# State additions of a gated delta-rule recurrence made by TensorE in PSUM and copied back by ScalarE, with the order of the surrounding work changed

## What was changed

TensorE first puts the decayed state into the four banks of `Wb` with the identity as weights (four matmuls of 512 columns), and the key products are accumulated on top. ScalarE copies the four banks to `ST`; VectorE adds nothing to the state any more. GpSimd makes the starts `y` of one step at a time: those of the odd step in the even step, ahead of the decay, and those of the even step in the odd step. In the odd step both halves of `bases` stand ahead of `queries`. VectorE turns the factors `r` of the next two steps at the end of the odd step, one into PSUM and one into a new SBUF tile `rS`.

```diff
 def start_sums(i, t):                                  # GpSimd
+    if blk == 0:
+        pool.wait_ge(tab_in[slot], (i + t // SPAN) * 16 + 16)
+    pool.wait_ge(older_done, done(i * SPAN + t - 2))
...
                     if not final:
                         rescale(i, s)
+                    if s % 2 == 0:
+                        start_sums(i, s + 1)
                     if not (last and s >= NBL):
                         decay_state(i, s)
                     outputs(i, s)
                     if s % 2 and not final:
                         pool.wait_ge(base_read, (i * NBL + s // 2) * 2 + 2)
-                        pool.wait_ge(older_done, done(n - 1))
-                        pool.wait_ge(k_loaded, done(n))
-                        start_sums(i, s, 1)
-                        pool.wait_ge(older_done, done(n))
-                        start_sums(i, s, 2)
+                        start_sums(i, s + 1)
...
+            def new_state(j, q, b):                    # ScalarE
+                act.wait_ge(u_fill, j + 1)
+                part = ST[:, b].rearrange("p (g q) i -> p q g i", q=QD)[:, q]
+                nc.scalar.activation(part, Wb[:, q].rearrange("p (g i) -> p g i", g=QD), ACT.Copy).then_inc(st_added, 1)
...
                         nc.scalar.activation(ET[:].rearrange("p g i -> p (g i)"), Wb[:, 3], ACT.Copy).then_inc(rows_read, 1)
+                        for q in range(QD):
+                            new_state(j, q, b)
...
                 pe.wait_ge(base_read, j * 2)           # TensorE, updates
+                pe.wait_ge(decayed, done(2 * j - 1))
+                for q in range(QD):
+                    nc.tensor.matmul(Wb[:, q].rearrange("p (g i) -> p g i", g=QD), ident[:], ST[:, b].rearrange("p (g q) i -> p q g i", q=QD)[:, q], start=True, stop=False)
                 for g in range(QD):
                     for q in range(QD):
-                        last = nc.tensor.matmul(..., start=True, stop=True, tile_position=(q * C, 0))
+                        last = nc.tensor.matmul(..., start=False, stop=g == QD - 1, tile_position=(q * C, 0))
...
                     bases(j, k, b, 0)                  # TensorE, odd
+                    bases(j, k, b, 1)
                 queries(i, s)
-                if not skip:
-                    bases(j, k, b, 1)
...
-            def add_state(j, q, b):                    # VectorE
-                dve.wait_ge(u_fill, j + 1)
-                part = ST[:, b].rearrange("p (g q) i -> p q g i", q=QD)[:, q]
-                TT(part, part, Wb[:, q].rearrange("p (g i) -> p g i", g=QD), ALU.add).then_inc(st_added, 1)
+            def r_of(s):
+                return (Eb[:, 1], rS[:])[s % 2].rearrange("p (t i) -> p t i", t=BL)
...
-                r_next = None if final else turn_r(i, s + 1)
+                if s % 2 and not final:
+                    r_ready[0] = turn_r(i, s + 1)
                 dve.wait_ge(t_ready, done(n))
...
+                if s % 2 and not final:
+                    r_ready[1] = turn_r(i, s + 2)
```

More of the change, by code:

```diff
@@ L744, in recurrence @@
         Nb = sb("Nb", [P, W2])
+        rS = sb("rS", [P, W2])
         qs = sb("qs", [P, 2, W2])
@@ L846, in _, with start_sums @@
             TT = nc.gpsimd.tensor_tensor
-            def start_sums(i, s, t):
-                t = s + t
+            def start_sums(i, t):
                 slot, blk = t // NBL % 2, t % NBL
+                if blk == 0:
+                    pool.wait_ge(tab_in[slot], (i + t // SPAN) * 16 + 16)
+                pool.wait_ge(older_done, done(i * SPAN + t - 2))
                 par = t % 2
@@ L921, in turn @@
                     if s % 2 and not final:
-                        t = s + 1
-                        if t % NBL == 0:
-                            pool.wait_ge(tab_in[t // NBL % 2], (i + t // SPAN) * 16 + 16)
                         pool.wait_ge(base_read, (i * NBL + s // 2) * 2 + 2)
-                        pool.wait_ge(older_done, done(n - 1))
-                        pool.wait_ge(k_loaded, done(n))
-                        start_sums(i, s, 1)
-                        pool.wait_ge(older_done, done(n))
-                        start_sums(i, s, 2)
+                        start_sums(i, s + 1)
                     if not (last and s >= NBL):
@@ L941, in _ @@
                 pool.wait_ge(tab_in[slot], 16)
-            start_sums(0, -1, 1)
-            start_sums(0, -1, 2)
+            start_sums(0, 0)
             with pool.Fori(0, TURNS - 1) as i:
@@ L1093, in updates @@
                         part = slice(q * C, (q + 1) * C)
-                        last = nc.tensor.matmul(Wb[:, q, g * D:(g + 1) * D], kT[part, b, g], ET[part, g], start=True, stop=True, tile_position=(q * C, 0))
+                        last = nc.tensor.matmul(Wb[:, q, g * D:(g + 1) * D], kT[part, b, g], ET[part, g], start=False, stop=g == QD - 1, tile_position=(q * C, 0))
                 last.then_inc(u_fill, 1)
@@ L1181, in turn_r, with solve @@
                 r = tabt[:, slot, :, C + blk * BL:C + (blk + 1) * BL].rearrange("p g t -> p t g")
-                return link.put(nc.vector.transpose(Eb[:, 1].rearrange("p (t i) -> p t i", t=BL), r))
-            def solve(i, s, r_ready, between):
+                return link.put(nc.vector.transpose(r_of(s), r))
+            def solve(i, s, r_ready):
                 slot, blk = s // NBL % 2, s % NBL
@@ L1189, in solve @@
                 E = Eb[:, 0].rearrange("p (t i) -> p t i", t=BL)
-                rL = Eb[:, 1].rearrange("p (t i) -> p t i", t=BL)
+                rL = r_of(s)
                 g = own[:, slot, blk * BL * BL:(blk + 1) * BL * BL].rearrange("p (t u) -> p t u", t=BL)
@@ L1211, in solve @@
                             later = carry(t, t2)
-                    if t in between:
-                        between[t]()
                     link.hold(near)
@@ L1222, in step @@
                 n = i * SPAN + s
-                j = i * NBL + s // 2
-                b = 0 if s // 2 % 2 else 1
                 if s % NBL == 0:
@@ L1230, in step @@
                 dve.wait_ge(k_loaded, done(n))
[L1231 to L1234, removed]
+                e = solve(i, s, r_ready[s % 2])
                 link.hold(e)
@@ L1238, in step @@
                 nc.vector.transpose(Eh[:, s % 2].rearrange("p b t h -> p t b h"), Eb[:, 0].rearrange("p (t b h) -> p t b h", t=BL, b=BATCH)).then_inc(eh_ready, 1)
-                if s % 2 == 0 and not skip:
-                    dve.wait_ge(decayed, done(n - 1))
-                    add_state(j, 0, b)
-                r_next = None if final else turn_r(i, s + 1)
+                if s % 2 and not final:
+                    r_ready[0] = turn_r(i, s + 1)
                 dve.wait_ge(t_ready, done(n))
@@ L1246, in step, with turn @@
                 TT(Es[:, s % 2].rearrange("p b i -> p (b i)"), Tb[:, 0:W2], phir[:, s // NBL % 2, s % NBL].rearrange("p b i -> p (b i)"), ALU.mult).then_inc(es_ready, 1)
[L1247 to L1251, removed]
+                if s % 2 and not final:
+                    r_ready[1] = turn_r(i, s + 2)
+            def turn(i, last):
+                r_ready = [0, 0]
                 for s in range(SPAN):
-                    skip = last and s >= SPAN - 2
-                    r_ready = step(i, s, r_ready, skip, last and s == SPAN - 1)
+                    step(i, s, r_ready, last and s >= SPAN - 2, last and s == SPAN - 1)
                 link.restart()
-                return 0
             for x in (k_loaded, eh_ready, es_ready):
@@ L1263, in _ @@
             turn_r(0, 0)
+            turn_r(0, 1)
             link.restart()
             with dve.Fori(0, TURNS - 1) as i:
-                turn(i, False, 0)
-            turn(TURNS - 1, True, 0)
+                turn(i, False)
+            turn(TURNS - 1, True)
 def ffn_and_output(nc, io, scratch):
```

## The program it belongs to

```python
def step(St, inp):
    kt, qt, vt, at, bt = inp
    Sk = jnp.einsum('bhij,bhj->bhi', St, kt)
    err = Sk - vt
    Sn = at[..., None] * St - (bt[..., None] * err)[..., None] * kt[:, :, None, :]
    ot = jnp.einsum('bhij,bhj->bhi', Sn, qt)
    return (Sn, ot)
...
_, outs = jax.lax.scan(step, S0, (tfirst(k), tfirst(q), tfirst(v), tfirst(a), beta.transpose(1, 0, 2)))
...
x = x + s * g
```

## The kernel as it stood

| what | value |
|---|---|
| time, median of 3 | 5859.92 us |
| time of the profiled execution | 5852.96 us, span 5851.2 us |
| TensorE busy | 4801.0 us (82%) |
| VectorE busy | 3935.1 us (67%) |
| ScalarE busy | 2071.8 us (35%) |
| GpSimd busy | 2105.1 us (36%) |
| GpSimd's decay of the state, line 888 | 595.1 us in 252, idle ahead of it 271.2 us, for its DMA |
| granted TensorE clock, mean | 0.932 of full speed |

### One profiled run, no edit

The page is one execution under the profiler, slowest core; times in us unless marked ns, Lnnn a source line. Parts: engine busy times, 40 slices in busy tenths (PEclk is TensorE's granted clock), DMA queues, the critical chain, the costliest instruction groups (busy, mean ns, idle before and its releaser), DMA issues. The chain is left out here.

```text
span 5851.2 us, 104353 instructions
## 1 busy us (share of the span) xinstructions
PE 4801.0 (82%) x31348; PEld 3534.5 (60%) x31348; DVE 3935.1 (67%) x10759; ACT 2071.8 (35%) x3423; POOL 2105.1 (36%) x3081
## 2 busy tenths in 40 slices
PE   2678778777738888888888888888859999999998
PEld 1244334334337777777777777777746666666666
DVE  3588888888848888888888888888833333333334
ACT  2567666676712222222222222222221333223331
POOL 0100000000047887878878787787820000000000
PEclk9889889888869999999999999999979999999999
DMA  0377776777755545555455554555530111001100
GB/s 29 113 159 154 142 146 159 148 140 156 156 137 155 157 148 164 156 155 157 148 164 153 158 157 147 165 156 155 158 129 22 44 44 44 13 31 43 44 29 4
DMA packets 903614, 693.29 MB, mean 118 GB/s; under 512 B 741776, under 2 KB 798240, under 8 KB 894752
## 3 DMA queue, kind: packets, MB, share of 16 engines
q1 hardware_dynamic: 903456, 691.22, 44.1%
HBM read 440.93 MB, written 250.13 MB: 118 GB/s over the span
## 5 line engine op out<-in xcount | busy, mean ns | idle before, releaser
L426 PE MATMUL pj<-xnT,w 128*128 128x512 f32 x2048 | 893.1, 596 | 26.8 <-DMA hmask<-in_mask 16.4
L648 DVE SCALAR_TENSOR_TENSOR acc<-raw,ph,acc 128x2048 f32<-128x2048 f32 x288 | 671.7, 2351 | 109.4 <-ACT acc L528 102.4
L426 PEld LDWEIGHTS pj<-xnT,w 128*128 128x128 f32 x2048 | 390.6, 192 | 508.5 <-issue 470.4
L888 POOL TENSOR_TENSOR ST<-ST,dect 128x1024 f32<-128x1024 f32 x252 | 595.1, 2362 | 271.2 <-DMA dect<-scr_dec 271.2
L1197 DVE SCALAR_TENSOR_TENSOR Nb<-Eb,own,Nb 128x32 f32<-128x32 f32 x2560 | 571.7, 248 | 63.5
L1194 DVE SCALAR_TENSOR_TENSOR Eb<-Nb,own,Eb 128x32 f32<-128x32 f32 x2048 | 510.9, 249 | 18.1
L935 POOL MEMSET Es<- 128x512 f32 x1 | 0.5, 525 | 1450.7 <-POOLq L254 1450.7
L1101 PE MATMUL Wb<-kq,ST 128*128 128x64 f32 x4064 | 481.9, 272 | 1.1 <-DMA kq<-scr_kqw 1.1
L1101 PEld LDWEIGHTS Wb<-kq,ST 128*128 128x128 f32 x4064 | 474.2, 192 | 1.3 <-issue 1.3
L440 PE MATMUL pg<-kqs 128*32 128x128 f32 (+1 forms) x4160 | 189.7, 349 | 322.2 <-ACT gsb L480 316.8
L961 ACT ACTIVATE Erow<-Tb 128x256 f32<-128x256 f32 x256 | 98.4, 384 | 923.1 <-DVE Es L1246 923.1
(11 more groups left out here) (231 smaller groups left out, 9891.2 us busy)
## 6 DMA issues: line engine op xcount, KB each, us to landing
dect<-scr_dec SPq DMA_DIRECT2D x252, 512.0 KB, 3.9
scr_tab<-tabs SPq DMA_DIRECT2D x32, 3328.0 KB, 16.5
tabt<-scr_tab SPq DMA_DIRECT2D x64, 1664.0 KB, 8.0
scr_kqw<-kqs SPq DMA_DIRECT2D x32, 2080.0 KB, 12.3
kq<-scr_kqw SPq DMA_DIRECT2D x129, 512.0 KB, 6.2
prod<-scr_gram SPq DMA_DIRECT2D x2064, 9.0 KB
phir<-scr_phi SPq DMA_DIRECT2D x64, 512.0 KB
scr_o<-o SPq DMA_DIRECT2D x128, 256.0 KB, 2.2
```

Of the source, the lines that this page charges most:

```text
L426: last = nc.tensor.matmul(pj[:, n], w[:, hh, k, ORDER[j]], xnT[:, k, t0:t0 + NT], start=(k == 0), stop=(k == KT - 1))
L648: ins = STT(out, raw[:, slot, k:k + SEQ], ph[:, hh, TAPS * which + k:TAPS * which + k + 1], out, ALU.mult, ALU.add)
L888: TT(part, part, dect[:, half], ALU.mult).then_inc(decayed, 1)
```

## Forecast, written ahead of the run

The prediction took a VectorE-TensorE loop as the bound before and TensorE after: 16.9 + 3.5 = 20.4 us per pair, plus 0.4 us of hand-overs, 20.8 us; 0.6 us more over 127 pairs, 75 us, gives 5940 us (5810 to 6070).

## Measured

The kernel now needs 6.0% more time.

The changed kernel takes 6208.49 us (median of 4), the kernel before 5858.53 us beside it: ratio 1.0595, 95% interval 1.0576 to 1.0613, 350 us slower. It was forecast slower, but 5940 us, in a range of 5810 to 6070 us.

What follows compares the result with a forecast made beforehand.

Steps and rivals of the forecast that it cites:

- 20.8 us per pair: The recurrence's new pace: TensorE's work of 20.4 us plus 0.4 us of hand-overs that TensorE can't fill.
- TensorE's added work: In each pair of steps, four float32 matmuls of 512 columns, 0.87 us each, 3.5 us more on TensorE.
- ScalarE's copies: In each pair, four copies of 0.6 us each, claimed to fit into ScalarE's idle time.
- VectorE's two additions: Two of four state additions stand inside the odd step's solve; most of their 1.3 us is on the path.
- the wait for `y`: TensorE's wait for the starts from GpSimd, 1.4 us per pair, claimed to mostly go.
- a loop between VectorE and TensorE: The recurrence before: VectorE's solve and TensorE's products follow each other, 20.2 us per pair, all engines but ScalarE nearly full.
- the lateness of the bases: In TensorE's 1.4 us wait per pair, GpSimd makes two y behind the bases; the change makes one, with bases earlier.
- TensorE's floor of 20.4 us: TensorE's busy time per pair after the change, 16.9 + 3.5 us, more than the 20.2 us a pair took.
- The forecast's way to the other side: Part of TensorE's busy time is fill of short bursts after waits and vanishes: 19.4 us per pair, about 5760 us.

## Afterwards

### Why the prediction was wrong

**Main cause.** The changed kernel lost its 350 us to the place of one tile. Of each two steps (a pair), the odd one has its factors `r`, which VectorE multiplies into every error vector, in a new SBUF tile. With these factors in PSUM, as before, turned one step ahead, and everything else of the change kept, the kernel took 5861.72 us, a ratio of 0.9996 to the kernel before. With the new tile, VectorE's multiplication has two large inputs in SBUF, and when GpSimd is at work it ends only when GpSimd's operation does: 1.84 us in place of 0.25 beside a decay of 2.36 us. All 479 multiplications of that tile that took over 0.3 us ended within 0.06 us behind a GpSimd operation. Summed, 551.9 - 1024 x 0.248 = 298 us. A further 0.42 us per pair, about 50 us, lies in the even step, in stretches where TensorE's granted clock was at its lower level (last section). The kernel before with only this tile in SBUF took 5937.5 us, 70 us more: there TensorE waited for GpSimd's `y` at that place anyway, and most of the longer solve fell into that wait. The Trainium skill states the rule in "SBUF — State Buffer", section "Who interferes with whom": a VectorE instruction with two SBUF inputs contends with a GpSimd instruction that reads SBUF, and the one that comes second blocks for the whole instruction. The trace agrees, with an end 0.05 us behind GpSimd's; no run here shows a GpSimd operation that only writes.

**The step that failed.** The forecast added up what leaves and what joins each engine, 20.8 us per pair, and put the new home of `r` at nothing, without a reason. The term that it lacked measured 2.24 us in the odd step and 0.42 us in the even one: a pair took 23.0 us, and 20.35 us without it. The kernel was forecast slower and came out slower, but that is luck: what the forecast made it slower by, TensorE's added work, cost nothing in this kernel once the tile was back (5861.72 against 5867.78 us).

**Right:** the identity matmuls. Forecast 3.5 us per pair, measured 3.6; of this 2.8 us are on the path of the even step (11.46 us with them, 8.68 us without). ScalarE's copies fit into its idle time. VectorE's two additions were on the path of the odd solve (7.42 us with them, 6.22 us without), and the wait for `y` (the starts of the next sums, made by GpSimd) went, as forecast: 109.7 us between 2000 and 3600 us before, none in the changed kernel.

**Wrong: what set the pace before.** The prediction had a loop between VectorE and TensorE. It was a ring of GpSimd, the DMA queue and a landing: 19.4 us of GpSimd's work from one late decay of the state to its outputs, 16.9 us in which the queue issues stores, tables and 16 loads ahead of the next decay factors, 4.1 us until these land, 40.35 us for four steps. Taking the identity matmuls out of the kernel with `r` in PSUM changed its time by 4.5 us (5857.24 against 5861.72 us); issuing one DMA of the kernel before ahead of the 16 loads gave 106 us (5763.26 us). The sign stood in the table of the time before: GpSimd idle for 271.2 us ahead of its decay, for its DMA. It got no term in the sum. Part of TensorE's wait for `y` came from it too: with the DMA moved it fell from 109.7 us in 79 pairs to 68.9 us in 82, from 1.4 to 0.84 us per pair; the rest is the lateness of the bases, as read.

**Wrong: TensorE's floor of 20.4 us.** The busy time of before held stretches at less than full clock (mean 0.94). Without the slow solve the granted clock was 1.00, and TensorE was busy 94.6% of 20.35 us, 19.3 us. The forecast's way to the other side, 19.4 us of TensorE's work, had this size, but not the pace: with `r` in PSUM and the ring loosened by the same move of one DMA a pair still took 20.05 us. So the change, with `r` in PSUM, is hidden under the ring: neither faster nor slower. With the ring loosened in both, it costs 66 us (5829.22 against 5763.26).

**The change in its parts.** TensorE's additions alone, in the old order, cost 323 us (6190.39 us); the new order takes them back to 5861.72 us; the tile in SBUF adds 347 us again. That the first and the last are so close is chance.

### What to carry to other kernels

When a diff gives an operand a new home, cost each VectorE instruction that reads it anew: look for a second SBUF input and for what GpSimd does at that time. When several engines are about four fifths busy and none is full, follow the late DMA waits round: a wait of up to 5.6 us once in four steps named the ring that set the pace. And take work off an engine in one run: if the time stays, the pace is set elsewhere. That does not make added work free: in the old order the same matmuls cost 323 us.

### What the runs showed of the hardware that was not expected

TensorE's granted clock moved with its pauses. In the changed kernel TensorE waits about 2 us in each odd step for the slow solve (139.0 us in 70 steps). After one such pause the matmuls behind it take nearly twice as long (timeline of TensorE; the last column is the idle time before):

```profile
3016.79 0.60 PE L1054 MATMUL Kb<-y,identB 128*128 128x256 f32 x2
3017.47 0.71 PE L1048 MATMUL Kb<-prod,Es 128*128 128x128 f32 x4
...
3038.93 0.44 PE L1074 MATMUL Tb<-identB,Eh 128*128 128x128 f32 x2 [2.15 <-DVE Eh L1238]
3039.20 0.96 PE L1054 MATMUL Kb<-y,identB 128*128 128x256 f32 x2
3039.96 1.14 PE L1048 MATMUL Kb<-prod,Es 128*128 128x128 f32 x4
3040.89 1.06 PE L1081 MATMUL Qb<-prod,Erow 128*128 128x128 f32 x4
```

Busy times and granted clock (the column after five busy times) in stretches of 4 us around these matmuls:

```profile
3032.00:3036.00 4.00, 4.00 (x36) 3.95 (x36) 3.89 (x13) 1.06 (x2) 3.17 (x5) 1.00 0.05 12
3036.00:3040.00 4.00, 1.85 (x13) 1.23 (x11) 3.82 (x15) 0.14 (x1) 1.66 (x5) 0.91 0.05 12
3040.00:3044.00 4.00, 3.40 (x18) 3.19 (x18) 3.13 (x13) 1.40 (x4) 4.00 (x9) 0.66 0.42 136
3044.00:3048.00 4.00, 4.00 (x20) 2.75 (x21) 3.60 (x18) 0.21 (x1) 3.74 (x5) 1.00 0.00 0
```

The clock falls from its level of 2.4 GHz to 1.2 GHz for part of these stretches (0.66 is their mix) and comes back. It does not follow each pause: after one of 1.99 us at 3016.52 the matmuls kept 0.60 and 0.71 us. With `r` in PSUM the mean over 3000 to 4000 us is 1.00:

```profile
3000.00:4000.00 1000.00, 946.11 (x7668) 780.92 (x7666) 719.05 (x2948) 315.59 (x689) 801.67 (x1183) 1.00 0.53 156
```

So filling TensorE's pauses gave back part of what the added matmuls cost: with `r` in PSUM and the identity matmuls TensorE is busy 94.6% of the time at a granted clock of 1.00, and without them 84.1% at 0.92. Its busy time grew by 2.2 us per pair for matmuls of 3.6 us. And a stall on VectorE was paid a second time on TensorE: the even step took 11.88 us in the changed kernel and 11.46 us without the stall. The excess stands in the even steps that hold a stretch at the lower level. Between 2000 and 3900 us, 28 of 83 even steps hold none, and these took 10.91 to 11.47 us; the other 55 took 12.21 us on average. One of each (the granted clock is behind the five busy times):

```profile
3018.22:3029.69 11.47, 10.77 (x88) 7.79 (x87) 6.75 (x30) 3.81 (x8) 8.61 (x14) 1.00 0.47 142
3041.14:3053.43 12.29, 11.61 (x88) 8.63 (x88) 6.74 (x30) 3.81 (x8) 8.14 (x13) 0.94 0.52 177
```
